# Last super-chunk of a parallel attention and low-rank feed-forward block: gelu blocks kept whole, second product and value products moved

**Trace summary.** One profiled execution on the slowest core, in us unless ns is written; L12 is line 12 of the kernel. 1 busy time (PEld: TensorE's weight loads), 2 busy tenths in 40 slices (PEclk: granted clock), 3 DMA queues, 4 the chain that ended last, 5 costly groups with the idle time before them and its releaser, 6 DMA issues.

```text
span 1713.7 us, 32839 instructions; the slowest of 8 cores (1709.6 to 1713.7 us)
## 1 busy us (share of the span) xinstructions
PE 1636.2 (95%) x9936; PEld 771.3 (45%) x9936; DVE 900.3 (53%) x1699; ACT 959.5 (56%) x3009; POOL 478.3 (28%) x346
## 2 busy tenths in 40 slices
PE   4989999999999999999999999999999999999955
PEld 2434444444444444444444444444444444444422
DVE  3146445463554646466464646646465564746544
ACT  2514555655556555655656565565656556566553
POOL 2004223222222322222332322223133232323333
PEclk9989999999999999999999999999999999999978
DMA  9972625435352433625244362533436243342414
GB/s 184 184 171 63 139 71 110 121 86 145 60 142 75 109 120 79 159 59 135 81 104 125 72 166 41 135 99 96 124 80 167 38 110 118 71 110 60 114 28 108
DMA packets 290391, 182.58 MB, mean 107 GB/s; under 512 B 263600, under 2 KB 263600, under 8 KB 288688
## 3 DMA queue, kind: packets, MB, share of 16 engines
q1 hardware_dynamic: 287056, 162.66, 38.3%
q0 software_dynamic: 3168, 17.83, 5.6%
HBM read 95.51 MB, written 33.55 MB: 75 GB/s over the span
## 4 chain that ended last, share of the span: by engine, by line
PE 81%; ACT 7%; DVE 5%; issue 3%; DMA 2%; POOL 1%; DVEq 0%; POOLq 0%; ACTq 0%; SPq 0%
PE B L394 21%; PE B L521 13%; PE B L533 13%; PE B L491 11%; PE B L406 9%; ACT Ex L850 5%; PE B L495 3%; PE B L474 2%; PE B L382 2%; PE B L436 2%; DVE negm L703 2%; PE B L467 2%; DMA AT<-Ex 1%; PE B L453 1%; ACT L850 1%
## 5 line engine op out<-in xcount | busy, mean ns | idle before, releaser
L850 ACT ACTIVATE Ex<-B,negm 128x128 bf16<-128x128 f32 x1024 | 364.4, 382 | 408.3 <-DVE negm L703 408.1
L340 POOL TENSOR_TENSOR Ex<-Ex,rz 128x1024 bf16<-128x1024 bf16 x128 | 242.6, 1896 | 906.7 <-DVE rz L724 901.9
L830 ACT ACTIVATE H_rot<-B,small 128x512 bf16<-128x512 f32 x512 | 347.6, 687 | 175.3 <-PE B L521 174.5
L521 PE MATMUL B<-P_fm,V 128*128 128x512 bf16 x1024 | 299.6, 379 | 1.1 <-DVE P_fm L665 1.1
L533 PE MATMUL B<-H_rot,U 128*128 128x512 bf16 x1024 | 296.7, 379 | 0.9 <-ACT H_rot L830 0.9
L491 PE MATMUL B<-wo,attn 128*128 128x512 bf16 x1024 | 246.5, 384 | 7.7 <-DVE E L715 4.6
L406 PE MATMUL B<-wv,xn_fm 128*128 128x512 bf16 x1024 | 240.8, 379 | 0.0
L394 PE MATMUL B<-xn_fm,wq 128*128 128x512 bf16 x1024 | 236.0, 382 | 3.4 <-ACT q_fm L837 1.9
L394 PE MATMUL B<-xn_fm,wk 128*128 128x512 bf16 x1024 | 230.9, 379 | 0.0
L352 POOL TENSOR_TENSOR out_st<-out_st,bob 128x1024 f32<-128x1024 f32 x64 | 149.6, 2349 | 285.9 <-DMA out_st<-L_attn_hidden_states 282.1
L850 ACT ACTIVATION_READ_ACCUMULATOR Ex<-B,negm 128x1 f32 x1024 | 225.9, 221 | 0.0
(11 more groups left out here) (64 smaller groups left out, 1507.0 us busy)
## 6 DMA issues: line engine op xcount, KB each, us to landing
out_st<-L_attn_hidden_states SPq DMA_DIRECT2D x64, 512.0 KB, 4.2
out<-out_st SPq DMA_DIRECT2D x64, 512.0 KB, 3.3
x_ring<-L_attn_hidden_states SPq DMA_DIRECT2D x56, 512.0 KB, 8.1
x_ring<-L_attn_hidden_states POOLq DMA_DIRECT2D x8, 512.0 KB, 17.5
V<-L_ffn_V POOLq DMA_DIRECT2D x2, 1024.0 KB, 24.7
U<-L_ffn_U POOLq DMA_DIRECT2D x2, 1024.0 KB, 30.2
wq<-L_attn_wq POOLq DMA_DIRECT2D x2, 1024.0 KB, 33.0
wk<-L_attn_wk POOLq DMA_DIRECT2D x2, 1024.0 KB, 44.5
```

Source lines behind the costliest of these rows:

```text
L340: gp.tensor_tensor(e, e, rz1[:, 8 * (n % 2):8 * (n % 2) + 8].unsqueeze(2) .to_broadcast([128, 8, 128]), ALU.mult).then_inc(p_norm, 1)
L521: mm = pe.matmul(out[:], V1[:, (g * 2 + rc) * 128:(g * 2 + rc + 1) * 128], P_fm[:, rc * 512:(rc + 1) * 512], start=(rc == 0), stop=(rc == 1))
L830: ac.activation(H_rot[:, (g % 4) * 512:(g % 4) * 512 + 512], B[b][:], AF.Gelu_apprx_tanh, bias=b1_f[:, g:g + 1]).then_inc(read[b], 1)
L850: ex = ac.activation(Ex[n % 2][:, (4 * r + p) * 128:(4 * r + p + 1) * 128], B[S_EVEN + r][:, p * 128:(p + 1) * 128], AF.Exp, bias=negm[:, ...
```

**Starting point.**

- time, median of 3 runs: 1714.79 us (1714.63 to 1715.61)
- profiled execution, its own time: 1715.39 us
- its span, slowest core (core 1): 1713.7 us; the eight cores 1709.6 to 1713.7
- busy: TensorE, VectorE, ScalarE, GpSimd: 1636.2, 900.3, 959.5, 478.3 us
- TensorE busy from 1640 to 1700 us, in stretches of 10 us: 2.15, 2.22, 8.35, 6.75, 5.52, 4.86 us
- granted TensorE clock in these stretches: 0.79, 0.50, 0.68, 0.83, 1.00, 1.00
- TensorE busy and clock, 1700 to 1714 us: 7.63 us, 0.76

**Reference program.**

```python
def attn(x):                       # chunks of 128 rows, 16 heads of 64
    q, k, v = (proj(w, b) for w, b in ((wq, bq), (wk, bk), (wv, bv)))
    a_intra = softmax(einsum('bhctd,bhcsd->bhcts', q, k) * scale)
    intra   = einsum('bhcts,bhcsd->bhctd', a_intra, v)
    s_inter = einsum('bhctd,bhjd->bhctj', q, k.mean(axis=3)) * scale
    s_inter = where(c >= j, s_inter, -inf)          # causal over chunks
    inter   = einsum('bhctj,bhjd->bhctd', softmax(s_inter), v.mean(axis=3))
    return einsum('bse,fe->bsf', merge(intra + inter), wo) + bo

def ffn(x):                        # 1024 -> 256 -> 4096 -> 256 -> 1024
    return gelu(x @ U1 @ V1 + b1) @ U2 @ V2 + b2

xn = layernorm(x)
out = x + attn(xn) + ffn(xn)
```

**Patch.** In the last super-chunk the 32 gelu blocks go to the buffers of wq and wk, which nothing needs any more, and the second product no longer stands between the blocks. It runs in four pieces of 16 matmuls, one behind the scores of each of the first four half-chunks, in one bank that its two halves use in turn; the projections begin one half-chunk later. The value product of a half-chunk stands behind the scores of the second one after it, with four buffers for the exponentials and two for the transposes (the added ones in the buffer of wv). The store of the super-chunk's first output tile and the residual load that follows it move from behind the fifth transpose to behind the seventh. In all super-chunks VectorE waits for the normalisation two half-chunks back before it writes the reciprocals.

```diff
+    last = 8 * (nsc - 1)
+    def ex_slot(n):
+        return n % 4 if n >= last else n % 2
+    def ex_of(n):
+        j = ex_slot(n)
+        return Ex[j][:] if j < 2 else wv[:, 1536 * (j - 2):1536 * (j - 1)]
+    def at_of(n):
+        return wv[:, 3072:4608] if n >= last and n % 2 else AT[:]
+    def h_of(i, g):
+        if i < nsc - 1:
+            return H_rot[:, (g % 4) * 512:(g % 4) * 512 + 512]
+        return (wq, wk)[g // 16][:, (g % 16) * 512:(g % 16) * 512 + 512]
...
-                if n:
+                if n > last + 1:
+                    sp.wait_ge(*full_of(("av", n - 2)))
+                elif n and n <= last:
                     sp.wait_ge(*full_of(("av", n - 1)))
-                sp.dma_start_transpose(out=AT[:].rearrange("p (b r) -> p b r", b=12),
-                                       in_=Ex[n % 2][:]).then_inc(d_tr, 16)
+                sp.dma_start_transpose(out=at_of(n).rearrange("p (b r) -> p b r", b=12),
+                                       in_=ex_of(n)).then_inc(d_tr[n % 2], 16)
...
-                    if s == 4:
+                    if s == (4 if i < nsc - 1 else 6):
                         store(4 * i)
                         load_res(4 * i + 3)
                     elif s == 6:
                         store(4 * i + 1)
                         load_res(4 * i + 4)
+            store(4 * nsc - 3)
             store(4 * nsc - 2)
             store(4 * nsc - 1)
...
                     gq = g - LAG
-                    if gq >= 0:
+                    if gq >= 0 and i < nsc - 1:
...
+            def second_product(i, rc, lo, hi):
+                if lo == 0:
+                    free_for(pe, ("q2", i, rc))
+                for g in range(lo, hi):
+                    pe.wait_ge(*read_of(("h", i, g)))
+                    mm = pe.matmul(B[TB][:], U2[:, g * 256 + rc * 128:g * 256 + rc * 128 + 128],
+                                   h_of(i, g), start=(g == 0), stop=(g == 31),
+                                   skip_group_check=True)
+                if hi == 32:
+                    mm.then_inc(full[TB], 1)
+            def attention_alone(i):
+                for s in range(8):
+                    n = 8 * i + s
+                    scores(n)
+                    scores2(n)
+                    if s < 4:
+                        second_product(i, s // 2, 16 * (s % 2), 16 * (s % 2) + 16)
+                    else:
+                        if s == 4:
+                            for rc in range(2):
+                                pe.wait_ge(*read_of(("q2", i, rc)))
+                        project_out(i, (s - 4) // 2, s % 2)
+                    if s >= 2:
+                        av(n - 2)
...
-                attention(i)
+                if i < nsc - 1:
+                    attention(i)
+                else:
+                    attention_alone(i)
+            project_out(nsc - 1, 2, 0)
+            av(8 * nsc - 2)
             project_out(nsc - 1, 2, 1)
             av(8 * nsc - 1)
...
                     ve.wait_ge(*read_of(("s", n, r)))
+                if n >= 2:
+                    ve.wait_ge(p_norm, n - 1)
                 ve.reciprocal(rz1[:, sl], z1[:, sl]).then_inc(v_rz, 1)
...
-                    if s >= 3:
-                        o_out(i, (s - 3) // 2, (s - 3) % 2)
-                    if s:
-                        av_out(n - 1)
+                    if more:
+                        if s >= 3:
+                            o_out(i, (s - 3) // 2, (s - 3) % 2)
+                        if s:
+                            av_out(n - 1)
+                    else:
+                        if s in (1, 3):
+                            q_out(i, s // 2)
+                        if s >= 4:
+                            o_out(i, (s - 4) // 2, s % 2)
+                        if s >= 2:
+                            av_out(n - 2)
```

More of the change, by code:

```diff
@@ L53, in ffn @@
                 fill(("h", i, g))
-            if g == LAG:
+            if g == LAG and i < nsc - 1:
                 fill(("q2", i, 0), S_EVEN)
@@ L84, in attention @@
                 fill(("bob", 1))
+            if not more:
+                if s in (1, 3):
+                    fill(("q2", i, s // 2), TB)
+                if s >= 4:
+                    fill(("o", i, (s - 4) // 2, s % 2))
+                if s >= 2:
+                    fill(("av", n - 2), AVB)
+                continue
             if s >= 3:
@@ L107, in bank_table @@
         attention(i)
+    fill(("o", nsc - 1, 2, 0))
+    fill(("av", 8 * nsc - 2), AVB)
     fill(("o", nsc - 1, 2, 1))
@@ L156, in build_nc @@
     Ex = [sb(f"Ex{j}", [128, 1536], BF16) for j in range(2)]
-    A2 = [Ex[j][:, 1024:1536] for j in range(2)]
     AT = sb("AT", [128, 1536], BF16)
     E2 = sb("E2", [128, 512], F32)
-    A2T = AT[:, 1024:1536]
     H_rot = sb("H_rot", [128, 4 * 512], BF16)
@@ L187, in build_nc @@
     d_cst, d_bob, d_xt = sem("d_cst"), sem("d_bob"), [sem("d_xt0"), sem("d_xt1")]
-    d_u1, d_v2, d_tr = sem("d_u1"), sem("d_v2"), sem("d_tr")
+    d_u1, d_v2, d_tr = sem("d_u1"), sem("d_v2"), [sem("d_tr0"), sem("d_tr1")]
     d_v1 = [sem("d_v1a"), sem("d_v1b")]
@@ L232, in st_tile, with turn_of, turn_before @@
         return out_st[:, (u % RR) * 1024:(u % RR + 1) * 1024]
+    last = 8 * (nsc - 1)
[6 more added lines that the diff above has]
+        return wv[:, 3072:4608] if n >= last and n % 2 else AT[:]
+    def turn_of(n):
+        return d_tr[n % 2], 16 * (n // 2 + 1)
+    def turn_before(n):
+        return turn_of(n - 4 if n >= last + 2 else n - 2)
+    def h_of(i, g):
+        if i < nsc - 1:
+            return H_rot[:, (g % 4) * 512:(g % 4) * 512 + 512]
+        return (wq, wk)[g // 16][:, (g % 16) * 512:(g % 16) * 512 + 512]
     def v_tile(c):
@@ L337, in normalise @@
                 c = n // 2
-                e = Ex[n % 2][:, 0:1024].rearrange("p (h k) -> p h k", h=8)
+                e = ex_of(n)[:, 0:1024].rearrange("p (h k) -> p h k", h=8)
                 gp.wait_ge(v_rz, n + 1)
@@ L343, in normalise @@
                 if n >= 2:
-                    gp.wait_ge(d_tr, 16 * (n - 1))
-                gp.tensor_tensor(A2[n % 2].rearrange("p (h j) -> p h j", h=8)[:, :, 0:c + 1],
+                    gp.wait_ge(*turn_before(n))
+                gp.tensor_tensor(ex_of(n)[:, 1024:1536]
+                                 .rearrange("p (h j) -> p h j", h=8)[:, :, 0:c + 1],
                                  E2[:].rearrange("p (h j) -> p h j", h=8)[:, :, 0:c + 1],
@@ L462, in av @@
                 free_for(pe, ("av", n))
-                pe.wait_ge(d_tr, 16 * (n + 1))
+                pe.wait_ge(*turn_of(n))
                 pe.wait_ge(*read_of(("v", i, 2 * cc + hf)))
@@ L468, in av @@
                               vm_bd[:, (4 * hf + p) * 128:(4 * hf + p + 1) * 128],
-                              A2T[:, p * 128:(p + 1) * 128],
+                              at_of(n)[:, 1024 + p * 128:1024 + (p + 1) * 128],
                               start=(p == 0), stop=False, skip_group_check=True)
@@ L475, in av @@
                                        v_tile(c)[:, f:f + 64],
-                                       AT[:, (4 * r + p) * 128:(4 * r + p + 1) * 128],
+                                       at_of(n)[:, (4 * r + p) * 128:(4 * r + p + 1) * 128],
                                        start=False, stop=True, skip_group_check=True)
@@ L665, in p_out, with q_out @@
                 ve.tensor_copy(P_fm[:, rc * 512:(rc + 1) * 512], B[b][:]).then_inc(read[b], 1)
[L667 to L671, removed]
+            def q_out(i, rc):
+                b = bank[("q2", i, rc)][0]
+                ve.wait_ge(*full_of(("q2", i, rc)))
+                ve.tensor_copy(Q_fm[:, rc * 512:(rc + 1) * 512], B[b][:]).then_inc(read[b], 1)
             def v_out(i, s):
@@ L753, in _ @@
             for j in range(2):
-                ve.memset(A2[j], 0.0)
+                ve.memset(Ex[j][:, 1024:1536], 0.0)
             ve.memset(eps[:], 1e-5)
@@ L762, in _ @@
                 p_out(0, rc)
-            q_out(0)
+            for rc in range(2):
+                q_out(0, rc)
             ve.tensor_copy(H_rot[:, 0:1024].rearrange("p (a b) -> p a b", a=8),
@@ L793, in _ @@
                     vm_add(i)
-                    q_out(i)
+                    for rc in range(2 if more else 0):
+                        q_out(i, rc)
                 for s in range(8):
@@ L806, in _ @@
                         p_out(i + 1, s)
+                    if n == last - 1:
+                        for j in range(2, 4):
+                            ve.memset(ex_of(last + j)[:, 1024:1536], 0.0)
                     if n == 2:
@@ L813, in _ @@
                         ve.memset(z2[:], 1.0).then_inc(v_bob, 1)
-                    if s >= 3:
-                        o_out(i, (s - 3) // 2, (s - 3) % 2)
-                    if s:
-                        av_out(n - 1)
+                    if more:
[4 more added lines that the diff above has]
+                    else:
+                        if s in (1, 3):
```

(13 more changed lines are left out.)

**Estimate beforehand.** TensorE was taken to bound the kernel except in the last super-chunk, where it waits for the softmax chain. The terms 11 + 2 - 1.5 = 11.5 us less gave 1703.3 us, range 1698.5 to 1709.5.

**Effect.** Run time went down by 1.0%.

The kernel after takes 1698.14 us (median of four, 1697.15 to 1698.37) against 1714.91 before (1714.63 to 1715.61): 16.8 us less, ratio 0.990 (0.9883 to 0.9918). The profiled execution took 1697.98 us, its span on the slowest core (core 3) 1696.2 us, all cores 1692.7 to 1696.2.

A forecast was written before the change was run, and what follows sets the result against it.

The forecast's parts named there:

- gelu sets the pace behind the 14th block: Last super-chunk, feed-forward part: after the 14th block ScalarE's gelu sets the pace, 18 blocks at 0.69 us, 12.4 us.
- Exponentials 11 us earlier: Last super-chunk: with 64 second-product matmuls moved into TensorE's waits, exponentials start near 1633 instead of about 1644.4, 11 us earlier.
- TensorE's part up to the 14th block: Last super-chunk: 28 first-product matmuls, three projections of ten and about 1.5 us of smaller products, estimated 14 us.
- its 1633: Last super-chunk: forecast start of the exponentials, after the gelus and the table load of 1.28 us.
- Half-chunks 2 us shorter: Last super-chunk: VectorE's sequence stays; first half-chunks lose one or two 0.7 us pieces and the transpose wait, about 2 us.
- The moved store delays the last transpose by 1.5 us: End of last super-chunk: store of tile 60 and following residual load, now next to the last transpose, may delay it 1.5 us.
- Nothing ahead of the last super-chunk: Code before the last super-chunk: the forecast placed the change's action in the last super-chunk; its sum has no term here.
- The rival that was named: Half-chunks: TensorE's clock stays low, four second-product pieces each overrun by some 4 us, about 1718 us; slower 0.06.

**Why the time fell by more than forecast.**

**Main cause.** In the last super-chunk TensorE has work throughout the feed-forward part and waits in the half-chunks behind it (busy 10.0 of 10 us from 1630 to 1640 us before, 2.2 of 10 from 1640 to 1650). The second low-rank product was half of TensorE's time between the gelu blocks, and the scores had to wait for its banks. Moving it into the half-chunks shortened the way from the first gelu to the first exponential from 38.21 to 24.86 us, 13.35 of the 16.8 us gained: 9.6 on the gelu blocks and 3.8 on the way from the last gelu to the first exponential. With the value products put back to one half-chunk behind their scores, the kernel took 1702.5 us, still 12.3 less than before, and this stretch took 24.83 us; with only the second product put back between the blocks it took 1709.4 us and the stretch 38.21. Where the product now stands its matmuls cost nothing: with 60 of the 64 left out the time was 1697.8 us, against 1698.1. Its two copies on VectorE cost 1.3 us, against the 4.0 us that the looser order of the value products takes off the half-chunks.

**What was right, and which steps failed.** A faster kernel was forecast, by 11.5 us to 1703.3, with a range down to 1698.5, on this mechanism: the product goes into TensorE's waits, gelu sets the pace behind the 14th block, and the half-chunks gain little because VectorE's list stays. The mechanism held; the measured 1698.14 lies 0.36 us below the range. The forecast's sum was 11 for earlier exponentials, 2 for the half-chunks, -1.5 for the tail, where a store moves next to the last transpose, and nothing for the code ahead of the last super-chunk. As means of the eight cores it came to 13.4 + 2.8 - 0.4 + 1.0 = 16.8 us. All four terms were off to the same side, the first the most.

- *Exponentials 11 us earlier.* They came 13.35 us earlier. TensorE's part up to the 14th block was about as estimated, 14.3 us for 14. The step that failed is the price of the gelus behind it: 18 at the mean length of their records, 0.69 us, makes 12.4 us. Without a gap they start every 0.58 us, and the 18 took 10.5 us; from the start of the later blocks' products to the end of the last gelu it took 11.2. In the kernel before most gelus waited for TensorE, so the row of mean lengths could not show that, but its timeline did: two gelus in a row took 1.27 us, not 1.38. The Trainium skill, page "ScalarE: Activation LUTs", section "What ACT_TABLE_LOAD costs", says that back-to-back activations overlap by about 93 ns; the trace agrees, with 0.69 - 0.58 = 0.11 us. The rest: scores and maxima lay wholly under the last gelus, and only the table load of 1.28 us stood between, where the forecast's sum leaves 2.3 us to its 1633.
- *Half-chunks 2 us shorter.* They took 42.96 us for 45.71, so 2.75 less; 2.05 of it lies in one half-chunk, the third, whose scores before stood behind a value product that had waited 6.21 us for its transpose. The order by itself gives 4.0 us there (41.68 us in the kernel that changed the order alone); the two copies of the second product, which now stand on VectorE's list between the maxima, take 1.3 of it back. In the kernel with the order alone ScalarE's wait ahead of the exponentials was 1.81, 2.42 and 3.10 us with none, one and two copies between, and the chain of waits after holds ScalarE and VectorE alone over most of this stretch, so VectorE's list is what bounds it.
- *The moved store delays the last transpose by 1.5 us.* It did not: the tail took 23.65 us, 23.55 before (means of the cores 23.7 and 23.3). SyncE's queue and GpSimd after, then the last value product before and after:

```profile
1674.07 0.78 SPq L315 DMA_DIRECT2D out<-out_st  x1
1677.38 0.33 SPq L298 DMA_DIRECT2D out_st<-L_attn_hidden_states  x1
1679.02 1.28 SPq L309 DMA_TRANSPOSE wv<-wv  x1
```

```profile
1677.84 1.04 POOL L384 TENSOR_TENSOR wv<-E,rz 128x512 bf16<-128x512 f32 x1
```

```profile
1701.12 0.59 PE L467 MATMUL B<-AT,vm_bd 128*128 128x128 bf16 x4 [4.15 <-DMA AT<-Ex]
```

```profile
1685.64 0.39 PE L507 MATMUL B<-wv,vm_bd 128*128 128x128 bf16 x4
```

The residual load went out at 1677.38, and the last transpose at 1679.02, 0.14 us behind the end of the normalisation that it waits for anyway (1677.84 + 1.04). The two value products of the tail then stood ready behind postponed projections: the last one ran at 1685.64 without a wait, where before it had waited 4.15 us for its transpose. That the postponed projections (four stand in this tail, three in that of before) took what the looser order saved there fits these rows, but no run shows it by itself.

- *Nothing ahead of the last super-chunk.* The forecast had the change act in the last super-chunk alone. The last super-chunk began 1.0 us earlier on the mean of the cores, and 0.9 us of that stands in the traces of all five kernels with the change. Its cause stays open: VectorE's added wait and the two semaphores of the transposes are both in all of them.

**The rival that was named,** second-product pieces at the lower clock overrunning their half-chunks, did not come about: TensorE was granted the full clock from 1630 to 1650 us and each piece took 3.6 us. Nor did the clock pay: with the product left out it was 0.56 and 0.50 there, and the time did not change. The rival's mechanism does exist: with VectorE's copies moved behind the next maxima, the kernel took 1706.0 us, and there one piece, behind a wait of 4.53 us for a copy, ran at the lower level on the chain of waits and took 6.34 us.

**What to carry to other kernels.**

The last turn of a software pipeline has no next turn to fill its waits: look at it by itself, and move work out of the stretch that one engine bounds into the waits that the lack of a next turn leaves. Price a stage that becomes back-to-back by the distance from start to start, not by the mean length of its records, and before moving a copy out of a loop see which product ahead of the next turn needs it.

**What the runs showed of the hardware.**

- Records of ScalarE overlap: 0.69 us long, 0.58 us from start to start for a gelu of 128x512; its table load of 1.28 us began 0.03 us behind the last gelu, and the exponential 0.01 us behind the load.
- TensorE at a granted clock of 0.50 to 0.56 over 20 us cost nothing where it was not on the chain: 1697.80 against 1698.14 us. Where a piece of 16 matmuls stood on the chain, with VectorE's copies moved behind the next maxima, the lower level made it 6.34 us long instead of 3.62.
